# Gate logits of a two-layer attention and expert kernel: tokens as the stationary operand, bias by a row of ones

**Profiler page.** How to read it: one execution, slowest core, us unless ns; L and a number is a source line. 1 busy time by engine, 2 the same in 40 slices (tenths; PEclk the granted TensorE clock), 3 DMA queues, 4 the chain that set the end, 5 groups by cost and what they waited for, 6 DMA issues and landing times.

```text
span 705.1 us, 14377 instructions
## 1 busy us (share of the span) xinstructions
PE 538.0 (76%) x4784; PEld 405.2 (57%) x4784; DVE 390.5 (55%) x2299; ACT 343.5 (49%) x785; POOL 328.6 (47%) x433
## 2 busy tenths in 40 slices
PE   4778887229999503389999999899999941699980
PEld 3665664117877502157776777676767620488770
DVE  3776865403344200477888888888988611134430
ACT  5687874203222003157878787788786730222210
POOL 2215647630488862222244545353634054037787
PEclk9999997559999855589999999999999975699996
DMA  3862112021884332423334444343334010336443
GB/s 109 201 231 63 52 35 77 19 63 49 192 180 42 34 45 64 131 63 110 109 119 147 118 133 127 119 119 114 119 101 112 11 56 7 81 71 103 68 37 35
DMA packets 68165, 64.61 MB, mean 92 GB/s; under 512 B 8632, under 2 KB 57393, under 8 KB 68092
## 3 DMA queue, kind: packets, MB, share of 16 engines
q1 hardware_dynamic: 51756, 50.15, 24.7%
q0 software_dynamic: 16336, 13.55, 12.4%
HBM read 35.86 MB, written 30.99 MB: 95 GB/s over the span
## 4 chain that ended last, share of the span: by engine, by line
PE 42%; issue 15%; POOL 14%; DVE 12%; DMA 8%; ACT 6%; SPq 2%; POOLq 0%; DVEq 0%; ACTq 0%
PE PS L1190 36%; POOL out L865 7%; PE PS L1187 5%; POOL xbuf L843 4%; DMA qk_parts<-parts 2%; DMA qs<-qk_parts 2%; ACT xn L615 2%; DVE junk L1161 2%; DMA acc<-ye,nums 2%; DVE bn L932 1%; SPq L549 1%; DMA qs<-mpT 1%; DVE nmx L1022 1%; ACT xr L615 1%; DMA xbuf<-xr,sidx 1%
## 5 line engine op out<-in xcount | busy, mean ns | idle before, releaser
L843 POOL DMA_INDIRECT xbuf<-xr,sidx x128 | 125.5, 980 | 128.8 <-DVE sidx L1002 95.8
L1161 DVE CUSTOM_DVE_ANT_0 junk<-PS,causal 128x128 bf16<-128x128 f32 (+1 forms) x512 | 152.7, 353 | 52.7 <-PE PS L1190 50.1
L783 ACT ACTIVATE px<-PS 128x768 f32<-128x768 f32 x128 | 102.0, 804 | 11.9 <-PE PS L1190 11.0
L1190 PE MATMUL PS<-qs,ks 75*128 75x256 bf16 (+1 forms) x512 | 96.5, 248 | 1.4 <-DMA qs<-mpT 0.9
L1190 PE MATMUL PS<-ks,qs 72*128 72x128 bf16 (+1 forms) x512 | 84.4, 255 | 11.5 <-DMA qs<-qk_parts 4.8
L1190 PE MATMUL PS<-xeT,w_sb 128*128 128x320 f32 x256 | 80.9, 466 | 5.3 <-issue 2.7
L865 POOL DMA_INDIRECT acc<-ye,nums x40 | 62.5, 1563 | 48.1 <-DVE nums L1083 28.3
L1190 PE MATMUL PS<-later,ident_b 128*128 128x128 bf16 x512 | 84.3, 220 | 0.0
L865 POOL DMA_INDIRECT out<-ye,nums x40 | 61.9, 1547 | 42.3 <-DVE nums L1083 28.5
L1190 PE MATMUL PS<-w_sb,hT 128*128 128x128 f32 x640 | 77.8, 279 | 3.9 <-DVE ye L1103 3.9
L1190 PEld LDWEIGHTS PS<-w_sb,hT 128*128 128x128 f32 x640 | 76.4, 195 | 6.5 <-DVE ye L1103 4.3
(11 more groups left out here) (139 smaller groups left out, 992.7 us busy)
## 6 DMA issues: line engine op xcount, KB each, us to landing
ks<-qk_parts SPq DMA_DIRECT2D x32, 288.0 KB
qs<-qk_parts SPq DMA_DIRECT2D x96, 96.0 KB
w_sb<-w SPq DMA_DIRECT2D x24, 256.0 KB, 3.3
qk_parts<-parts SPq DMA_DIRECT2D x32, 192.0 KB, 2.4
xe<-xbuf SPq DMA_DIRECT2D x32, 131.0 KB
xbuf<-fill POOLq DMA_DIRECT2D x2, 1310.0 KB, 16.1
xbuf<-fill SPq DMA_DIRECT2D x2, 1310.0 KB, 12.2
X<-x SPq DMA_DIRECT2D x16, 128.0 KB, 2.3
```

What stands on the lines that cost most here:

```text
L783: nc.scalar.activation(px[:, n, :, :], PS[:, EXPS + 2 * (n % 2):EXPS + 2 * (n % 2) + 2, 0:SC], ACT.Exp, scale=SCALE).then_inc(e_exp, 1)
L843: nc.gpsimd.indirect_dma_start(out=xbuf[k][s % TOPK], out_offset=bass.IndirectOffsetOnAxis(ap=sidx[:, rp, s:s + 1], axis=0), in_=xr[:, rp, ...
L1161: ins = nc.vector.tensor_tensor_reduce(out=junk[:, half, j, c0:c1], in0=PS[:, SCORES + j % 2, c0:c1], in1=causal[:, c0:c1], scale=1.0, sca ...
L1190: return nc.tensor.matmul(dst, w, x, start=start, stop=stop)
```

**Old kernel.**

| what | value |
|---|---|
| time, median of 3 runs | 705.49 us (704.14 to 705.96) |
| the profiled execution | 706.91 us, span of its trace 705.1 us |
| TensorE (PE) busy | 538.0 us, 76% of the span, mean granted clock 0.881 of full |
| VectorE (DVE) busy | 390.5 us, 55% |
| ScalarE (ACT) busy | 343.5 us, 49% |
| GpSimd (POOL) busy | 328.6 us, 47% |
| chain that ended last | PE 42%, issue 15%, POOL 14%, DVE 12%, DMA 8%, ACT 6% |

**Task.**

```python
x = x + attn_a(layernorm(x))     # one head
x = x + ffn(layernorm(x))        # experts, first time
x = x + attn_b(layernorm(x))     # 16 heads of 8, causal
x = x + ffn(layernorm(x))        # experts, second time

def ffn(h):                      # E = 8 experts, D = 128, FF = 512, 2 per token
    logits = x @ gate_w.T + gate_b
    probs = softmax(logits)
    topk_prob, topk_idx = top_k(probs, 2)
    # for each of the two choices: the tokens are numbered in their expert,
    # scattered into buffers of 320 slots, run through
    # relu(xb @ W1 + b1) @ W2 + b2, and added back with their weight
```

**Patch.** Before, the gate weights (128x8) are the stationary operand and all 512 tokens are streamed past them; the logits come out as 8x512, ScalarE copies them to SBUF and adds the bias, and TensorE turns them back in four transpositions. After, each of the four token tiles is the stationary operand and the 8 gate columns are streamed; a matmul of a row of ones (1x128, stationary) with the bias (1x8) opens each accumulation. VectorE reads the logits from PSUM. The step `r_shift` and its bank use are gone, and the tables name `r_logits` where VectorE and the others named `r_shift` or no longer name it.

```diff
@@ ON_PE
-    (1, 0): ("q k q f_qk r_logits q k q k r_shift k q q k pv_old q m_turn k t_tile0 k t_tile1 k pv_new t_turn q"),
+    (1, 0): ("q k q f_qk r_logits q k q k k q q k pv_old q m_turn k t_tile0 k t_tile1 k pv_new t_turn q"),
@@ ON_ACT
-    (1, 0): ("f_qk r_logits r_shift e e r_exp f_mid pv_old m_turn f_rsqrt t_tile0 e t_tile1 e pv_new t_turn f_norm"),
+    (1, 0): ("f_qk r_logits e e r_exp f_mid pv_old m_turn f_rsqrt t_tile0 e t_tile1 e pv_new t_turn f_norm"),
@@ ON_DVE
-    (1, 0): ("m_split f_qk f_stats m r_logits m m m r_shift m pv_old m r_choose r_choose2 m_turn t_tile0 t_tile1 "
+    (1, 0): ("m_split f_qk f_stats m m m m r_logits m pv_old m r_choose r_choose2 m_turn t_tile0 t_tile1 "
...
@@ rest_of_routing
-        order = [("r_logits", before_last), ("r_stats", last), ("r_shift", before_last)]
+        order = [("r_logits", before_last), ("r_stats", last)]
...
-    gate_sb, gb_sb = sb("gate_sb", [P, E]), sb("gb_sb", [E, 1])
+    gate_sb, gb_sb = sb("gate_sb", [P, E]), sb("gb_sb", [1, E])
...
-    lgT = sb("lgT", [E, R * P])
+    one_row = sb("one_row", [1, P])
...
@@ ScalarE, route
             elif p == "r_logits":
-                k = full(p)
-                nc.scalar.activation(lgT[:, :], PS[0:E, MISC + k, :], ACT.Identity, bias=gb_sb[:, 0:1]).then_inc(m_free[k], 1)
-            elif p == "r_shift":
                 shared.next(p)
@@ GpSimd, constants
+        nc.gpsimd.memset(one_row[:, :], 1.0)
@@ VectorE, route
-            elif p == "r_shift":
+            elif p == "r_logits":
                 k = full(p)
                 lg = PS[:, MISC + k, 0:R * E].rearrange("p (t e) -> p t e", t=R)
...
@@ TensorE, route
             elif p == "r_logits":
                 k, dst = bank(p)
-                mm(dst[0:E, :], gate_sb[:, :], xrT[:, :]).then_inc(m_full[k], 1)
-            elif p == "r_shift":
-                k, dst = bank(p)
                 for t in range(R):
-                    ins = transpose(dst[:, t * E:(t + 1) * E], lgT[:, tile(t)])
+                    part = dst[:, t * E:(t + 1) * E]
+                    mm(part, one_row[:, :], gb_sb[:, :], True, False)
+                    ins = mm(part, xrT[:, tile(t)], gate_sb[:, :], False, True)
                 ins.then_inc(m_full[k], 1)
@@ TensorE, attend
-            routing("r_shift", i - 2, rp)
```

More of the change, by code:

```diff
@@ L85 @@
     (0, 1): ("t_out f_v f_turn m_turn pv_old pv_new r_newton r_turn"),
-    (1, 0): ("f_qk f_res f_low r_logits r_shift f_newton pv_old m_turn t_tile0 t_tile1 pv_new t_turn"),
+    (1, 0): ("f_qk f_res f_low r_logits f_newton pv_old m_turn t_tile0 t_tile1 pv_new t_turn"),
     (1, 1): ("r_count pv_old f_v t_out scatter scatter m_turn scatter scatter pv_new f_turn"),
@@ L91 @@
     (0, 1): ("t_out f_v t_store stacks f_turn m_turn pv_old pv_new r_turn"),
-    (1, 0): ("f_qk stacks r_logits r_shift pv_old m_turn t_tile0 t_tile1 f_store pv_new t_turn x_load"),
+    (1, 0): ("f_qk stacks r_logits pv_old m_turn t_tile0 t_tile1 f_store pv_new t_turn x_load"),
     (1, 1): ("r_count pv_old f_v stacks t_out m_turn pv_new f_turn t_store"),
 }
-ROUTE = ["r_stats", "r_stats2", "r_rsqrt", "r_newton", "r_norm", "r_norm2", "r_turn", "r_logits", "r_shift", "r_exp", "r_choose",
+ROUTE = ["r_stats", "r_stats2", "r_rsqrt", "r_newton", "r_norm", "r_norm2", "r_turn", "r_logits", "r_exp", "r_choose",
          "r_choose2", "r_onehot", "r_count", "r_slots"]
 LAST = ["late"] * (R * TOPK // 2) + ["t_tile0", "t_tile1", "t_turn", "t_out", "t_store"] + ROUTE + ["scatter"] * (R * TOPK)
-SHARED_OF_A = 2 * 4
+SHARED_OF_A = 3
 FIRST = 1
@@ L102 @@
 FILL_AT = 6
-AFTER = {"r_logits": "r_turn", "r_shift": "r_logits"}
+AFTER = {"r_logits": "r_turn"}
 SHARED = {p for unit in ON_PE.values() for p in unit.split()} - {"q", "k"}
@@ L342, in shared_of_attention_a @@
     def shared_of_attention_a(shared):
-        for _ in range(PAIRS * SHARED_OF_A // 2):
+        for _ in range(PAIRS * SHARED_OF_A):
             shared.next("")
@@ L461, in _ @@
                 sp.dma_start(X[:, b * T:(b + 1) * T, :], x_in[b].rearrange("(t p) d -> p t d", p=P)).then_inc(x_ld[par], 16)
-        sp.dma_start(gb_sb[:, :], gate_b.rearrange("(e a) -> e a", a=1)).then_inc(rest_ld, 16)
+        sp.dma_start(gb_sb[:, :], gate_b.rearrange("(a e) -> a e", a=1)).then_inc(rest_ld, 16)
         sp.dma_start(gate_sb[:, :], gate_t).then_inc(rest_ld, 16)
@@ L644, in route @@
             elif p == "r_logits":
-                k = full(p)
-                nc.scalar.activation(lgT[:, :], PS[0:E, MISC + k, :], ACT.Identity, bias=gb_sb[:, 0:1]).then_inc(m_free[k], 1)
-            elif p == "r_shift":
                 shared.next(p)
             elif p == "r_exp":
-                k, value = shared.at["r_shift"]
+                k, value = shared.at["r_logits"]
                 act.wait_ge(m_free[k], value + FIRST)
@@ L685, in attend @@
                 exps(par)
-            for p in ("r_shift", "r_exp"):
-                routing(p, i - 2, rp)
+            routing("r_exp", i - 2, rp)
             if within(i, end=PAIRS - 1):
@@ L959, in route @@
                 newton(1, g, slice(0, R))
-            elif p in ("r_turn", "r_logits"):
+            elif p == "r_turn":
                 shared.next(p)
-            elif p == "r_shift":
+            elif p == "r_logits":
                 k = full(p)
@@ L1025, in attend @@
                 nc.vector.tensor_scalar(nb[:, par, :], nmx[:, par, :], SCALE, None, ALU.mult).then_inc(a_nb, 1)
-            for p in ("r_logits", "r_shift"):
-                routing(p, i - 2, rp)
+            routing("r_logits", i - 2, rp)
             if within(i - 1):
@@ L1201, in bank @@
             k, value = shared.next(p)
[L1202 to L1205, removed]
+            need(pe, m_free[k], value - 1 + FIRST)
             return k, PS[:, MISC + k, :]
```

**Predicted.** The prediction took routing to matter only on the serial chain behind each attention: two rounds together about 2.1 us less, the first attention's six pairs zero on balance, the second about equal, giving 703.4 us, range 700.8 to 706.4 us.

**Effect.**

| | before | after |
|---|---|---|
| median | 704.82 us (699.49 to 705.96, 4 runs) | 747.52 us (742.82 to 752.10, 4 runs) |
| profiled execution, span of its trace | 706.91 us, 705.1 us | 752.10 us, 750.3 us |
| mean granted clock of TensorE in it, 1 is full | 0.881 | 0.842 |

What follows compares the result with a forecast made beforehand.

Steps and rivals of the forecast that it cites:

- The price of a pass: Logits rounds: 16 weight loads at 0.125 to 0.18 us, priced from nearest rows, give 2.0 to 2.4 us against 1.87.
- That old and new cost TensorE about the same in the second attention: Second attention, TensorE nearly full: old and new logits forms cost it about the same; no size in us given.
- The stated way to end slower: First attention: 16 loads cost 2.4 us or more, delaying six pairs' scores, 3.3 us; about 707 us; slower 0.15.
- zero on balance: First attention, six pairs: logits 0.1 to 0.5 us more each, set against the transposition back leaving TensorE's stream.
- The gain at the ends: Behind each attention: 1.40 us of copy and transpositions leaves the chain, netting 0.8 to 1.3 us in each round.

**Why the prediction was wrong.**

The prediction was 703.4 us, 2 us faster; measured were 747.5 us, a ratio of 1.068 to the time before, 45 us by the span. The main cause is the bias by a row of ones: it makes eight more weight loads in a round and puts one-row operands in turn with 128-row ones, which lengthens each pass and brings TensorE's granted clock to half in and behind the rounds. (A round is the logits of one pair of sequences, a pass one weight load with the matmul of its 8 columns; the change has 16 passes a round.) With the bias added by VectorE instead, and all else of the change kept, the kernel took 1.000 (0.997 to 1.004) of the time before. With all 16 passes kept, but ones and bias filled up with zeros to 128 rows, it took 1.030: about 3.0 of the 6.8 points go with the eight more passes, and 3.8 with their single row and its turn with the others.

**The price of a pass** was the first step that failed. It was taken from the weight loads of transpositions at the lower clock, 0.125 to 0.18 us, giving 2.0 to 2.4 us a round. At that clock a pass took 0.27 us and a round 4.27 us; at the full clock 0.154 and 2.47 us. The 0.18 us is the time of four loads that lie partly over each other; the four transpositions with them held TensorE for 1.13 us, 0.28 us each, as the chain of the kernel before has it:

```profile
579.04 1.13 PE PS L1187 x4
```

At the lower clock even the eight passes without the row of ones took 1.88 us, 0.24 us each. And the transpositions all had equal rows: at the full clock a pass took 0.112 us where all operands had 128 rows, and 0.154 us with 1 and 128 rows in turn. The Trainium skill, "TensorEngine Tiling (Array Packing)", section "Key Properties", says that changing the tiling mode of the array drains TensorE. If a one-row operand is handled in a mode of its own, that would account for the turn between the kinds, 0.18 us against 0.11 us between two passes of one kind; the runs show the longer step, not the mode. The same skill's "TensorE: Matmul & The Clock Gate", section "LDWEIGHTS (loading the stationary operand)", has the load's time go by columns and not by rows; the loads here agree, with medians of 184 ns for 1 row and 189 ns for 128. So it is not the load itself that makes the turn longer.

**That old and new cost TensorE about the same in the second attention** was wrong. 8 passes cost less than the old form (0.81 us against 0.95 and 0.34 us), 16 nearly twice as much (2.47 us). With the old form made nearly as long as that (2.38 us), by more streaming, the kernel took 1.026 of the time (1.017 to 1.035), so this part is about 2.6 of the 6.8%.

**The clock did not occur in the prediction at all**, and it is the larger part. In the second attention its mean went from 0.99 to 0.91: behind six of the seven rounds it stood at 0.50, for 41 us in all, such as 6.56 us right behind a round in which TensorE had not been idle. By estimate that is about 20 of the 28.5 us lost there. In the first attention the scores behind such a round took 3.76 us instead of 2.17 us. Behind the seven rounds of the old form made longer by streaming, and behind those of eight passes without the row of ones, the clock did not fall in the second attention. The trace before already showed what the clock does to the logits. They took 0.95 us in one pair and 1.80 us in another, at a granted clock (third figure from the end) of 1.00 and 0.50:

```profile
39.59:40.54 0.95, 0.95 (x3) 0.09 (x2) 0.00 (x0) 0.54 (x2) 0.00 (x0) 1.00 0.90 323
53.14:54.94 1.80, 1.80 (x3) 0.10 (x2) 0.00 (x0) 0.45 (x2) 1.50 (x2) 0.50 0.28 88
```

The Trainium skill, "TensorE: Matmul & The Clock Gate", section "Why this matters for your kernels", ties drops in mid-kernel to idle gaps of TensorE. Here the clock fell right behind 2.47 us that the profile shows as busy throughout, so this trace does not agree that an idle gap is needed.

**The stated way to end slower**, loads that delay the scores in six pairs, was the right place for a part but too small. 3.3 us were allowed for the first attention, and the forecast put it at zero on balance; it lost 19.7 us. In its six pairs the logits held TensorE for 10.4 us more, and the scores behind them took 9.2 us more.

**The gain at the ends** (0.8 to 1.3 us in each of two rounds) was lost in the change itself: its last round took 4.29 us to the maximum instead of 3.27 us. Without the row of ones it took 2.14 us, a gain of 1.13 us, the size forecast, but with 8 passes where the forecast had 16; and 1 or 2 us of 700 are below what these runs can tell.

What stays open is why the clock falls behind these passes. The same 16 passes with full rows still took 1.030, and the one-row ones put together 1.048, so the number of passes, the single row and the turn from one to the other all have a part in the time. Streaming 128 columns instead of 8 left the mean clock at 0.98 in the second attention and at 0.71 in the first, and spreading the passes out did not help (1.076). No run here sets the clock alone, so its share is worked out and not measured.

**What to carry to other kernels.**

A bias by a row of ones is not free: in float32 it is two more weight loads for each tile, of another shape than their neighbours. Where the outputs are as small as 8 columns a tile, an operation of 0.19 us on the engine that reads them anyway does the same. Before many short matmuls are put into the stream of a full TensorE, look in the trace for a group of the same shape in the same order, and look at the granted clock behind it, since the matmuls that follow pay for it.

**What the runs showed of the hardware that was not expected.**

The granted clock fell to half behind rounds in which TensorE was busy all the time: 0.99 in the 2.47 us of the passes, 0.50 in the 6.56 us that follow. In the same stretch it fell behind none of the seven rounds of the old form that held TensorE for 2.38 us, and behind one of the seven with 16 passes of full rows.

At the full clock a float32 pass with 8 columns took 0.112 us where all operands had 128 rows, the same among one-row passes (0.11 us apart), and 0.154 us where the two stood in turn; the turn from a one-row to a 128-row pass took 0.18 us. With 128 columns the passes in turn took 0.21 us, while passes of equal rows took 2.03/16 = 0.127 us.
